# Attention probabilities: TensorE transposes replaced by block transposes and transfers

### What does this kernel compute?

```python
a = jnp.einsum('bhnd,bhmd->bhnm', q, k) * scale + bias
row_nonzero = jnp.any(a != 0, axis=-1, keepdims=True)
a = jnp.where(row_nonzero, a, -jnp.inf)
p = jax.nn.softmax(a, axis=-1)
p = jnp.where(jnp.isnan(p), 0.0, p)
o = jnp.einsum('bhnm,bhmd->bhnd', p, v)
```

### What was edited?

The diff takes the transposes of the probabilities out of TensorE's slots, and ScalarE's copies of them out of PSUM. VectorE now transposes, for each of four blocks of 32 columns, all 16 heads in 32 x 32 squares into `flip`; it also transposes the inverse row sums, and GpSimd multiplies the blocks by them. A square then has to go to the partitions of its columns: for each block SyncE issues three transfers of 64 KB between partitions, and ScalarE copies the square that is already in place. The product with V reads `by_block`. SyncE's slots are unrolled, and a scratch size of the program is set. The last two graphs are still turned by TensorE.

```diff
+        QUADS = 4
+        BLK = P // QUADS
+        flip = sb("flip", [P, QUADS, HEADS, BLK])
+        inv_flip = sb("inv_flip", [P, HEADS, BLK])
+        by_block = probT[:, :, :].rearrange("p h n -> p (h n)").rearrange("p (i h n) -> p i h n", i=QUADS, h=HEADS)
...
+                b = t - 1
+                if live(b):
+                    for j in range(QUADS):
+                        wait(sp, block_normalised, QUADS * b + j + 1)
+                        for q in (q for q in range(QUADS) if q != j):
+                            sp.dma_start(by_block[BLK * j:BLK * j + BLK, q, :, :],
+                                         flip[BLK * q:BLK * q + BLK, j, :, :]).then_inc(exchanged[j], 16)
...
-            run_slots(sp, slot, -4)
+            run_slots_unrolled(slot, -4)
...
+                    wait(pool, inv_flipped, b + 1)
+                    for j in range(QUADS):
+                        wait(pool, flipped, QUADS * b + j + 1)
+                        pool.tensor_tensor(flip[:, j, :, :], flip[:, j, :, :], inv_flip[:, :, :],
+                                           ALU.mult).then_inc(block_normalised, 1)
...
-                    wait(pe, probT_copied, C * (t - 1))
...
-                def turn(c):
-                    b = t - 1
-                    if not live(b):
-                        return
-                    if c == 0:
-                        wait(pe, normalised, b + 1)
-                        if live(t):
-                            wait(pe, biased, HPC * (t + 1))
-                        wait(pe, probT_copied, C * b)
-                    for h in range(HPC):
-                        last = pe.transpose(ps_heads[c][:, h * P:(h + 1) * P],
-                                            prob[:, pv_mod(u, -1, 2), HPC * c + h, :], ident[:, :])
-                    last.then_inc(turned, 1)
-
                 def times_v(c):
                     b = t - 1
                     if not live(b):
@@ -600,11 +611,13 @@
                     if c == 0:
                         wait(pe, v_copied, b + 1)
                         wait(pe, y_split, b - 1)
-                    wait(pe, probT_copied, C * b + c + 1)
+                        for j in range(QUADS):
+                            wait(pe, exchanged[j], 16 * (QUADS - 1) * (b + 1))
+                        wait(pe, diagonal_copied, QUADS * (b + 1))
                     for h in range(HPC):
                         col = (HPC * c + h) * HD
                         last = mm(ps_c[HD * h:HD * h + HD, c * P:(c + 1) * P],
-                                  v[:, pv_mod(u, -1, 4), col:col + HD], probT[:, HPC * c + h, :], True, True)
+                                  v[:, pv_mod(u, -1, 4), col:col + HD], by_block[:, :, HPC * c + h, :], True, True)
...
-                turn(0)
-                turn(1)
-                turn(2)
-                turn(3)
...
-                def copy_turned(c):
-                    if live(t - 1):
-                        wait(act, turned, C * (t - 1) + c + 1)
-                        wait(act, pv_done, t - 1)
-                        act.activation(probT[:, HPC * c:HPC * (c + 1), :].rearrange("p h n -> p (h n)"),
-                                       ps_heads[c][:, :], ACT.Copy).then_inc(probT_copied, 1)
...
+                def copy_diagonal(j):
+                    b = t - 1
+                    if live(b):
+                        wait(act, block_normalised, QUADS * b + j + 1)
+                        wait(act, pv_done, b)
+                        rows = slice(BLK * j, BLK * j + BLK)
+                        act.activation(by_block[rows, j, :, :], flip[rows, j, :, :], ACT.Copy).then_inc(diagonal_copied, 1)
+
                 copy_projected(0, u, ps_a)
                 copy_projected(1, u, ps_b)
+                copy_diagonal(0)
+                copy_diagonal(1)
                 if live(t + 2):
                     wait(act, v_done, t + 3)
                     wait(act, pv_done, t - 1)
                     act.activation(v[:, pv_mod(u, 2, 4), :], ps_a[:, :], ACT.Copy).then_inc(v_copied, 1)
-                for c in range(C):
-                    copy_turned(c)
-
+                copy_diagonal(2)
...
+                copy_diagonal(3)
...
+                    wait(dve, inv_flipped, b)
                     dve.reciprocal(inv_sum[:, :], row_sum[:, p2, :]).then_inc(sum_inverted, 1)
+
+                    def flip_block(j):
+                        wait(dve, exchanged[j], 16 * (QUADS - 1) * b)
+                        wait(dve, diagonal_copied, QUADS * (b - 1) + j + 1)
+                        dve.transpose(flip[:, j, :, :], prob[:, p2, :, BLK * j:BLK * j + BLK]).then_inc(flipped, 1)
+
+                    flip_block(0)
                     wait(dve, sum_inverted, b + 1)
                     dve.scalar_tensor_tensor(out=inv_sum[:, :], in0=abs_max[:, p2, :], scalar=0.0,
                                              in1=inv_sum[:, :], op0=ALU.not_equal,
                                              op1=ALU.mult).then_inc(zero_rows_out, 1)
+                    flip_block(1)
                     wait(dve, zero_rows_out, b + 1)
-                    dve.tensor_tensor(prob[:, p2, :, :], prob[:, p2, :, :],
-                                      inv_sum[:, :].unsqueeze(2).to_broadcast([P, HEADS, P]),
-                                      ALU.mult).then_inc(normalised, 1)
+                    wait(dve, block_normalised, QUADS * b)
+                    dve.transpose(inv_flip[:, :, :], inv_sum[:, :].unsqueeze(2).to_broadcast([P, HEADS, BLK])
+                                  ).then_inc(inv_flipped, 1)
+                    flip_block(2)
+                    flip_block(3)
...
-    nc = bacc.Bacc("TRN2", target_bir_lowering=False, num_devices=1)
+    nc = bacc.Bacc("TRN2", target_bir_lowering=False, num_devices=1, dynamic_dma_scratch_size=1024)
```

More of the change, by code:

```diff
@@ L199, in graph_block_program @@
         normalised = sem("normalised")
+        flipped = sem("flipped")
+        inv_flipped = sem("inv_flipped")
+        block_normalised = sem("block_normalised")
+        diagonal_copied = sem("diagonal_copied")
+        exchanged = [sem(f"exchanged{j}") for j in range(QUADS)]
         last_inverted = sem("last_inverted")
@@ L416, in tail @@
                 load_x(L)
-                sp.wait_ge(turned, C * B)
+                sp.wait_ge(turned, 2 * C)
                 load_place(3)
@@ L714, in scores @@
                 pe.wait_ge(biased, HPC * b)
-                pe.wait_ge(probT_copied, C * (b - 1))
                 for c in range(C):
@@ L724, in turn @@
                 if b < L:
-                    pe.wait_ge(normalised, b + 1)
+                    pe.wait_ge(normalised, 1)
                     pe.wait_ge(biased, HPC * (b + 2))
@@ L728, in turn @@
                     pe.wait_ge(last_normalised, c + 1)
-                pe.wait_ge(probT_copied, C * b)
+                    pe.wait_ge(probT_copied, C)
                 for h in range(HPC):
@@ L738, in times_v @@
                 for c in range(C):
-                    pe.wait_ge(probT_copied, C * b + c + 1)
+                    pe.wait_ge(probT_copied, C * (b - L + 1) + c + 1)
                     for h in range(HPC):
@@ L791, in sum_rows @@
                 at = (e * 2 + kind) * D
-                pe.wait_ge(probT_copied, C * B)
+                pe.wait_ge(probT_copied, 2 * C)
                 pe.wait_ge(moments_added, B - 2)
@@ L944, in copy_turned @@
                 for c in range(C):
-                    act.wait_ge(turned, C * b + c + 1)
+                    act.wait_ge(turned, C * (b - L + 1) + c + 1)
                     act.activation(probT[:, HPC * c:HPC * (c + 1), :].rearrange("p h n -> p (h n)"),
@@ L1029, in slot @@
                     wait(dve, ld_adj[u % 2], 16 * (half(i, u) + 1))
-                    wait(dve, turned, C * (t - 1))
+                    wait(dve, flipped, QUADS * (t - 1))
                     for h in range(HPC):
@@ L1139, in add_bias @@
                 dve.wait_ge(ld_adj[b % 2], 16 * (b // 2 + 1))
-                dve.wait_ge(turned, C * (b - 1))
+                dve.wait_ge(flipped, QUADS * (b - 1))
                 for h in range(HPC):
@@ L1148, in invert_sums @@
                 dve.wait_ge(exp_done, b + 1)
+                dve.wait_ge(inv_flipped, b)
                 dve.reciprocal(inv_sum[:, :], row_sum[:, b % 2, :]).then_inc(sum_inverted, 1)
@@ L1166, in normalise_last @@
                 dve.wait_ge(last_exp_done, c + 1)
-                dve.wait_ge(normalised, L)
+                dve.wait_ge(normalised, 1)
                 dve.reciprocal(inv_sum[:, heads], row_sum[:, L % 2, heads]).then_inc(last_inverted, 1)
```

### Where does the old version spend its time?

One profiled execution on the slowest core, in us unless ns is written; L12 is line 12 of the kernel. 1 busy time (PEld: TensorE's weight loads), 2 busy tenths in 40 slices (PEclk: granted clock), 3 DMA queues, 4 the chain that ended last, 5 costly groups with the idle time before them and its releaser, 6 DMA issues.

```text
span 2697.5 us, 61313 instructions
## 1 busy us (share of the span) xinstructions
PE 2570.3 (95%) x20258; PEld 2137.7 (79%) x20258; DVE 2101.4 (78%) x4083; ACT 1782.9 (66%) x6186; POOL 891.0 (33%) x527
## 2 busy tenths in 40 slices
PE   7899999999999999999999999999999999977665
PEld 6788888888888888888888888888888888865554
DVE  5977878777787787877877778777787787875887
ACT  4666666666666666666666666666666666665988
POOL 2133333223233233322323333323232233122877
PEclk9999999999999999999999999999999999988888
DMA  5545545445454454444545445445454454587997
GB/s 218 191 163 184 179 165 191 165 174 188 163 192 166 180 186 168 180 172 167 196 163 183 169 179 194 164 174 181 165 189 166 181 191 155 195 317 309 413 420 286
DMA packets 154767, 538.26 MB, mean 200 GB/s; under 512 B 17554, under 2 KB 50322, under 8 KB 107666
## 3 DMA queue, kind: packets, MB, share of 16 engines
q1 hardware_dynamic: 154514, 534.87, 53.3%
HBM read 425.75 MB, written 109.05 MB: 198 GB/s over the span
## 4 chain that ended last, share of the span: by engine, by line
PE 88%; DVE 3%; ACT 3%; ACTq 2%; issue 2%; POOL 0%; DMA 0%; SPq 0%; DVEq 0%; POOLq 0%
PE bank L541 79%; PE bank L592 8%; ACT bnT L1523 2%; ACTq L1507 2%; ACTq L1523 1%; PE bank L1419 1%; DVE prob L1049 1%; PE bank L1458 0%; DVE prob L1032 0%; DVE x_in L1588 0%; DVE table_area L1604 0%; ACT prob L873 0%; DMA prob<-wqT 0%; DVE abs_max L1060 0%; DVE neg_max L1055 0%
## 5 line engine op out<-in xcount | busy, mean ns | idle before, releaser
L873 ACT ACTIVATE prob<-prob,neg_max 128x128 f32<-128x128 f32 x2024 | 783.1, 395 | 7.8 <-DVE abs_max L1060 7.8
L497 POOL TENSOR_TENSOR norm<-norm,constants 128x1 f32<-128x1 f32 x125 | 68.5, 548 | 1402.0 <-DVE norm L1104 1402.0
L873 ACT ACTIVATION_READ_ACCUMULATOR prob<-prob,neg_max 128x1 f32 x2024 | 392.7, 194 | 0.0
L487 POOL TENSOR_TENSOR moments<-moments,conv 128x1024 f32 x122 | 296.2, 2428 | 233.7 <-ACT conv L920 208.1
L859 ACT ACTIVATE qk<-bank 128x512 f32<-128x512 f32 x256 | 152.6, 597 | 319.5 <-PE bank L541 319.5
L1032 DVE SCALAR_TENSOR_TENSOR prob<-bank,adj_in 128x512 f32<-128x512 f32 x508 | 314.4, 682 | 10.2 <-PE bank L541 10.2
L1049 DVE TENSOR_TENSOR prob<-prob,inv_sum 128x2048 f32<-128x2048 f32 x126 | 291.0, 2309 | 4.3
L1055 DVE TENSOR_REDUCE neg_max<-prob 128x16 f32<-128x2048 f32 x127 | 289.4, 2279 | 0.0
L1060 DVE TENSOR_REDUCE abs_max<-prob 128x16 f32<-128x2048 f32 x127 | 289.3, 2278 | 0.0
L473 POOL TENSOR_TENSOR xT_lo<-xT_in,xT_hi 128x1024 fp32r<-128x1024 f32 x62 | 274.8, 4432 | 5.0
L866 ACT ACTIVATE probT<-bank 128x512 f32<-128x512 f32 x504 | 260.3, 612 | 12.1 <-PE bank L592 12.1
(11 more groups left out here) (179 smaller groups left out, 5912.4 us busy)
## 6 DMA issues: line engine op xcount, KB each, us to landing
expert_hi<-expert_hi_scratch SPq DMA_DIRECT2D x123, 1024.0 KB, 4.8
expert_lo<-expert_lo_scratch SPq DMA_DIRECT2D x123, 1024.0 KB, 6.9
x_in<-x SPq DMA_DIRECT2D x128, 256.0 KB, 2.6
x_scratch<-x SPq DMA_DIRECT2D x128, 256.0 KB, 2.4
conv_in<-conv_scratch SPq DMA_DIRECT2D x32, 1024.0 KB, 11.9
x_in<-x_scratch SPq DMA_DIRECT2D x32, 1024.0 KB, 10.3
out<-x_in SPq DMA_DIRECT2D x32, 1024.0 KB, 13.6
xT_in<-xT SPq DMA_DIRECT2D x63, 512.0 KB, 3.5
```

Source lines behind the costliest of these rows:

```text
L487: pool.tensor_tensor(acc, acc, conv[:, :, :].rearrange("p k d -> p (k d)"), ALU.add).then_inc(moments_added, 1)
L873: last = act.activation(prob[:, par2, h, :], prob[:, par2, h, :], ACT.Exp, bias=neg_max2[:, par2, h:h + 1], scale=2.0, accum_out=row_sum[: ...
```

### How long did it take before?

| what | value |
|---|---|
| time, median of 3 runs | 2696.97 us (2695.55 to 2698.09) |
| span of the profiled execution | 2697.5 us |
| busy over the span | PE 95%, DVE 78%, ACT 66%, POOL 33% |
| busy from 1000 to 1500 us | PE 500.00 us, DVE 392.33, ACT 325.95, POOL 152.24 |
| granted TensorE clock there | 1.00 |
| chain that ended last | PE 88%, DVE 3%, ACT 3% |
| DMA queue of the kernel, 1000 to 1500 us | 48.4% of 16 engines, 178 GB/s in all |
| expert loads, 1024 KB each, issue to landing | 4.8 us and 6.9 us |
| issues of the two adjacency loads in one slot | at 1209.21 us and 1209.75 us |

### Did it help?

Change in run time: +4.2%.

| kernel | median us | runs | ratio to before |
|---|---|---|---|
| before | 2697.53 (2695.55 to 2700.48) | 4 | 1 |
| after | 2811.66 (2809.57 to 2815.48) | 4 | 1.0425, 95% interval 1.041 to 1.044 |

The change makes the kernel slower by 114 us. The profiled execution of after has a span of 2807.8 us. By the starts of the `abs_max` reduction, one in each slot, the first eight slots account for 14 us of the difference to the trace of before, the last eleven for 11 us, and the steady part between for 84 us.

The account below looks back on a forecast made before the run. The exchange chain of about 17 us, longer than TensorE's and VectorE's 16.8 us, was to bound slots at 17.5 us, 1.2 us less; 125 slots save 150 us, hence 2550 us, range 2480 to 2690 us.

Parts of the forecast that it names:

- TensorE sets the pace and 1.9 us of transposes leave its slot: Steady slots, TensorE busy without a gap: removing 16 transposes, 1.9 us of 18.7 us, alone worth some 230 us over 125 slots.
- GpSimd adds four multiplies of 1.2 us and has room: GpSimd's work in a slot: four added multiplies of 512 elements, 1.2 us each, for which it has room.
- VectorE's own cycle is 16.8 us: VectorE's slot: 18.7 us, less 2.65 us of idling, plus 0.7 us of work, about 16.8 us, level with TensorE.
- VectorE's cycle has no other term: VectorE's slot: the sum counted only the lost pass of 2.3 us, 3.0 us of flips and inverse, and 2.65 us of idling.
- The exchange: Previous product to next product, through exponentials, flips, multiply, twelve issues and landing: about 17 us, the longer chain; slots of 17.5 us.
- ScalarE swaps four copies for four: ScalarE's work in a slot: four copies replaced by four others, so unchanged.
- The other side: Transfers queue behind two 1 MB expert loads, landing 2 us later; slots 19.5 us, about 2800 us; chance of slower 0.23.

### Why was the prediction wrong?

The kernel was forecast at 2550 us and took 2812 us, to the other side. The main cause: the new order of GpSimd's work makes VectorE stand still. GpSimd's split of the next inputs (a subtraction of 2.4 us) ran behind the new multiplies and met a small product on VectorE, 16 elements a partition, which took 1.83 us instead of 0.17 us; late by that, VectorE met GpSimd's sum of moments with its ranking of experts, 1.96 us instead of 0.21 us. The slots with these collisions, half of all, took 20.1 us or more and the others mostly 17.7 us, where the kernel before needs 18.7 us. With that subtraction alone replaced by two shorter copies of one operand, which leaves it out of the computation, the kernel took 2684.55 us, 127 us less, and was half a percent below before (ratio 0.9949, 0.9932 to 0.9966).

- *TensorE sets the pace and 1.9 us of transposes leave its slot.* Right: they are gone, and TensorE waits for the turned probabilities instead.
- *GpSimd adds four multiplies of 1.2 us and has room.* This step failed. The multiplies took 1.29 us and GpSimd was only 50% busy; but a running GpSimd instruction holds up some of VectorE's work: here its products of two tiles and, beside the multiplies, the doubling of the maxima, while reductions and block transposes kept their times. The room was there in time and not in the order. The trace of before held the warning: the same subtraction took 4.54 us beside VectorE's pass, where after has 2.4 us.
- *VectorE's own cycle is 16.8 us.* Mis-sized by that step: in the slots with a collision it came to 20.1 us (VectorE busy for 18.7 us of 20.0 us in one), with 1.66 us lost on the product, 1.75 us on the ranking and 0.43 us on the doubling of the maxima, which meets the multiplies in every slot. The block transposes (flips) themselves were estimated well, 0.68 us each against 0.6 us.
- *VectorE's cycle has no other term.* Missed: VectorE runs a loop of eight slots, and in the changed kernel its turn idled it for about 3 us, twelve times. In the kernel before VectorE idled 0.49 us at that place; why it idles longer now stays open. With VectorE's slots written out alone the kernel took 2755.54 us, 56 us less; about a third of this, by an estimate from these rows, is the slot behind the turn, where TensorE ran the product at half its clock after the longer wait (3.69 us instead of 2.23 us for the product with V and the scores). With both edits, the copies and the written-out slots, it took 2622.38 us, 2.7% under before.
- *The exchange (flips, multiplies, twelve transfers, their landing), a chain of about 17 us and slots of 17.5 us.* Right: most slots without a collision took 17.6 to 17.7 us. Its terms were off in both directions, which cancelled in part by luck: an issue took 0.63 us, not 0.5, a landing 2.0 us, not 2.2. With a third of the transfers (the rest of the data left where it was) these slots fell to 16.7 us and the kernel to 2711.15 us, while the slots with a collision stayed at 20.05 us: the train of transfers sets only the slots without one.
- *ScalarE swaps four copies for four.* Right: 629 ns each against 612 ns.
- *The other side: transfers queue behind the expert loads.* It is not what made the kernel slow: in the steady part the median landing stayed 2.0 us. Single slots do show it or something like it: in one without a collision the twelve issues took 8.35 us instead of 7.5 us and the last landing 2.92 us, and the slot took 18.57 us. With both edits such slots lift the mean to 17.75 us, where most take 17.56 us; what held these transfers up was not taken apart. Once near the end a transfer took 10.96 us beside two loads of 1 MB, issued just behind it; the last slots lost 11 us in all. What the 14 us lost in the first slots consist of was not taken apart either.

Moving the split back ahead of the multiplies gave only 52 us (2760.05 us), since the collision moved to the inverses; with VectorE's loop written out too the kernel took 2702.35 us, level with before within 0.4%. SyncE's written-out slots and the scratch size, parts of the change, were never taken away alone.

### What carries over to other kernels?

When work moves between VectorE and GpSimd, lay the two timelines over each other: a long GpSimd instruction can stop a tiny VectorE one for its whole rest (products of two tiles here, not reductions or block transposes), and busy shares don't show it, since the stopped engine counts as busy. A small operation that is unchanged and whose mean rises several times over is the sign (0.17 us to 0.98 us here). When an engine that filled every slot is relieved, what it hid (an order, a train of issues) comes onto the path, and an engine can idle longer at the turn of a loop whose body changed (3 us instead of 0.5 us here); so sum the next chain over all its instructions, loop turns included, before counting the whole gain.

### What did the runs show of the hardware that was not expected?

TensorE's granted clock fell after it had waited. Stretches of after around one product with V (us, busy us of PE, PEld, DVE, ACT, POOL, then the granted clock, DMA share and GB/s):

```profile
1199.00:1203.00 4.00, 4.00 (x19) 3.19 (x17) 4.00 (x6) 3.73 (x15) 3.92 (x3) 1.00 0.44 106
1203.00:1205.70 2.70, 0.49 (x4) 0.11 (x2) 2.23 (x6) 1.98 (x8) 0.42 (x2) 0.95 0.39 93
1205.77:1207.60 1.83, 1.83 (x32) 1.48 (x32) 1.36 (x4) 0.00 (x0) 1.50 (x2) 0.50 1.00 395
1207.60:1209.30 1.70, 1.70 (x36) 1.55 (x32) 1.63 (x3) 1.54 (x6) 1.33 (x1) 0.63 1.00 335
1209.30:1212.00 2.70, 2.70 (x16) 2.24 (x13) 2.49 (x5) 2.13 (x12) 0.00 (x0) 1.00 0.46 74
```

TensorE was busy 0.49 of 2.70 us, and the product then ran at 0.50, the 1.2 GHz level, and took 1.93 us; after a wait of 0.52 us in another slot it took 1.08 us. In this slot it cost nothing, since the scores ended at 1209.37 us and VectorE reached for them at 1209.57 us or later, behind its ranking. Behind a turn of VectorE's loop it did cost: there TensorE had waited 2.90 us for the transfers, the granted clock was 0.50 in the product, and the product and the scores held the chain that ended last for 3.69 us from 1147.67 us on, against 2.23 us from 1167.51 us on in the next slot, whose clock was 1.00. The chain shows 3.69 to 3.79 us behind seven of the twelve turns.
